# Attention scores of a transformer block: masked full-height operands become 32-row strips placed through a DRAM image

## The chip, the core and the metric

The kernel runs on one core of a Trainium2 chip. The metric is device time in microseconds (us) of one execution; a median over executions is given where there are several.

## What is computed

One block over 32 batches of 256 rows by 128: layer norm and causal attention with 16 heads of width 8, then layer norm, RMS norm and a mixture of 8 experts of which each row takes 2. Cut to what matters here:

```python
Q = (x @ W_Q.T).reshape(b, s, H, HD).transpose(0, 2, 1, 3)      # K, V alike; H = 16, HD = 8
attn = jnp.einsum('bhqd,bhkd->bhqk', Q, K) / jnp.sqrt(jnp.float32(HD))
bias = slopes[:, None, None] * rel[None, :, :]                   # slope per head times min(k - q, 0)
attn = jnp.where(causal[None, None], attn + bias[None], -jnp.inf)
attn = jax.nn.softmax(attn, axis=-1)
out = jnp.einsum('bhqk,bhkd->bhqd', attn, V)
return out.transpose(0, 2, 1, 3).reshape(b, s, d) @ W_O.T
# then x = x + that; the experts: acc + w_e * ((silu(xf @ W1a + b1a) * (xf @ W1b + b1b)) @ W2 + b2)
```

## The kernel before

It has two parts. **Part A** (to about 780 us) does the attention and picks the experts of each row; **part B** runs the 39 expert slots and adds up. The change is in part A, and in how part B's weights are loaded meanwhile.

Part A is a software pipeline written out by hand: `schedule` calls `iteration(i, h, even)` on every engine, for i from -2 to NB + 3 and the two halves h = 0 and 1; i from 6 to NB - 5 runs in a hardware loop over two batches. One pass of `iteration` is called a half here. In half (i, h) TensorE makes, for one of the two head groups of 8 heads, the **scores for the maxima** of batch i + 1 (`scores_for_max`, tile s1, query rows on the partitions) and the **scores for the exponential** of batch i (`scores_for_exp`, tile s2, key rows on the partitions), each in three rounds u = 0, 1, 2 of two PSUM banks. VectorE reduces s1 to maxima (`maxima`), splits them in a high and a low part (`split_maxima`), TensorE transposes these, ScalarE copies them to `maxT`, and SP places them by DMA in rows of the query operand, so that s2 already has the maximum subtracted; ScalarE's `Exp` writes `pk0` and `pk1`, and `weigh_values` multiplies by the values with the sum of weights as a ninth column. Further work of a half: normalising and transposing the input, `values`, the normalised output (`weighted_values`), its transposes and the output projection, and the router, split over a pair of batches (`pick`, `scaled_rows`, `places_of_rows`, `send_rows`).

The operands of the scores stand in 32 rows per head, four heads on 128 partitions: 8 rows each of high and low parts, and rows for the bias and the maximum. `project` makes all rows by a matmul with constants (L798) and one with the weights (L799), two channels for the keys and two for the queries in every half; ScalarE casts them to `hi` (L460, L484); `stack` (L539) puts high and low rows together as `ks` and `qs`. One matmul makes the scores of up to four heads at once: the stationary side has all four heads (128 rows), the moving side is `km` or `qm`, which has, for each head, its own 32 rows and zeros elsewhere. VectorE copies `km` (`masked_keys`, L547, four copies a half), GpSimd copies `qm` (`masked_queries`, L372, four a half). Behind each scores matmul a bf16 matmul with the identity adds the causal mask (L812, L817, L829, L835).

What sets the order is the program of each engine: an engine takes its instructions in the order of `iteration`, and semaphores make it wait. `weigh_values` comes in two pieces, one at a half's end (c = 0) and one at the next half's start (c = 1). SP issues four small DMAs `qm<-maxT` per half (L328). At the start SP issues the loads in one go, all of the experts' weights among them.

## Time and profile before

| | |
|---|---|
| median of 3 runs | 1240.35 us (1239.26 to 1241.06) |
| the profiled execution: its own time, its span | 1238.6 us, 1236.7 us |
| TensorE busy / VectorE / ScalarE / GpSimd | 1092.5 / 928.1 / 558.2 / 528.3 us |
| mean granted TensorE clock | 0.957 |
| last half of part A with scores for maxima and exponential | ends near 747 us |

The span runs from the first to the last instruction; about 2 us lie around it. Busy time is the union of the instructions' spans on an engine, and a matmul's record includes its way through the array, so a busy TensorE is not one that streams all the time.

### The profile page before, as it was taken

Reading aid. Unit: us, or ns where it says so; the run is one execution under the profiler, and the core shown is the slowest. Engines: PE = TensorE matmul, PEld = TensorE weight load, DVE = VectorE, ACT = ScalarE, POOL = GpSimd, SP = SyncE. Lnnn points to the kernel's source line nnn. Section 1 sums busy time; section 2 is a strip of 40 time slices with the busy share of each in tenths; the row PEclk is TensorE's granted clock in tenths of the full one; section 3 lists DMA queues with packets and bytes.
Section 4 is the critical chain, followed back from the end, with each engine's and each line's share of the span. In section 5 each row is a group of like instructions: output and inputs, shape, how many; then the busy total and the mean of one; then the engine's idle time right before and its main releaser. Section 6 shows DMA issues by size and latency. Waiting matters only on the chain. (4 is left out here: it accounts for less than half of the span.)

```text
span 1236.7 us, 27399 instructions
## 1 busy us (share of the span) xinstructions
PE 1092.5 (88%) x7876; PEld 774.7 (63%) x7877; DVE 928.1 (75%) x2357; ACT 558.2 (45%) x1054; POOL 528.3 (43%) x724
## 2 busy tenths in 40 slices
PE   4899999999999999999999997169999999999940
PEld 2566655655655655655555654158888888888840
DVE  5888888989989989989889985346656565665628
ACT  1455544544544544544544543034444444444425
POOL 4223254454454454554554553504334433443330
PEclk9899999999999999999999998579999999999985
DMA  9100000000000000000000000241121112111129
GB/s 311 75 3 3 3 20 7 15 19 3 17 19 3 17 19 1 19 19 1 19 19 2 20 21 19 78 159 57 54 60 54 56 55 59 54 56 54 43 96 337
DMA packets 48888, 60.18 MB, mean 49 GB/s; under 512 B 7536, under 2 KB 37360, under 8 KB 48560
## 3 DMA queue, kind: packets, MB, share of 16 engines
q1 hardware_dynamic: 39760, 40.80, 10.5%
q0 software_dynamic: 9088, 18.89, 4.6%
q8 instruction: 20, 0.33, 0.1%
q14 instruction: 20, 0.16, 0.0%
HBM read 35.54 MB, written 27.12 MB: 51 GB/s over the span
## 5 line engine op out<-in xcount | busy, mean ns | idle before, releaser
L372 POOL TENSOR_SCALAR qm<-qs 32x512 fp32r<-32x512 f32 x256 | 160.7, 628 | 232.6 <-DVE qs L539 180.4
L1125 POOL DMA_INDIRECT expert_outputs<-ys,result_now x156 | 149.4, 958 | 246.3 <-DVE ys L1227 208.7
L562 DVE TENSOR_REDUCE negmax<-s 128x2 f32<-128x512 f32 (+1 forms) x384 | 245.2, 680 | 6.4 <-issue 2.9
L1262 PE MATMUL ab_ps<-xhl,w_now 128*128 128x512 f32 x936 | 236.1, 401 | 3.2 <-DVE w_now L1221 2.7
L1198 DVE SCALAR_TENSOR_TENSOR hT<-ab_ps,bias_now,sa 128x512 f32<-128x512 f32 x156 | 117.0, 750 | 105.3 <-ACT sa L1153 66.8
L1262 PEld LDWEIGHTS ab_ps<-xhl,w_now 128*128 128x128 f32 x936 | 171.4, 190 | 37.1 <-DVE w_now L1221 4.0
L1153 ACT ACTIVATE sa<-ab_ps,bias_now 128x512 f32<-128x512 f32 x156 | 107.6, 690 | 192.4 <-PE ab_ps L1262 189.2
L490 ACT ACTIVATE pk<-s 128x512 f32<-128x512 f32 x256 | 139.5, 599 | 42.3 <-PE s L835 42.2
L1283 PEld LDWEIGHTS y_psb<-w,hT 128*128 128x128 f32 x1248 | 145.2, 192 | 4.5 <-issue 1.4
L1283 PE MATMUL y_psb<-w,hT 128*128 x1248 | 145.7, 275 | 1.0 <-DVE hT L1198 1.0
L407 POOL DMA_INDIRECT expert_inputs<-xrows,slot_now x112 | 109.7, 980 | 45.8 <-issue 34.2
L547 DVE CAST km<-ks 32x512 fp32r<-32x512 f32 x256 | 117.3, 458 | 5.5 <-DVE slot_now L680 2.9
L832 PE MATMUL s<-qm,ks 128*128 128x512 f32 x256 | 116.3, 505 | 0.5 <-ACT pk L472 0.3
L815 PE MATMUL s<-km,qs 128*128 128x512 f32 x256 | 109.2, 485 | 0.6 <-DVE negmax L562 0.6
L456 ACT CAST maxT<-x 16x256 fp32r<-16x256 f32 x64 | 23.2, 362 | 175.1 <-PE x L907 175.1
L539 DVE SCALAR_TENSOR_TENSOR ks<-hi,cf,x 128x512 fp32r<-128x512 f32 x64 | 47.8, 747 | 46.7 <-ACT hi L460 46.7
L845 PE MATMUL x<-pk,va 128*32 128x256 f32 x1024 | 81.8, 391 | 0.0
L811 PE MATMUL s<-km,qs 128*128 128x512 f32 x128 | 63.5, 517 | 19.6 <-DVE negmax L562 17.0
L798 PE MATMUL x<-cb 128*128 128x256 bf16 x256 | 71.0, 277 | 8.3 <-issue 3.7
L799 PE MATMUL x<-xnT,wk 128*128 128x256 f32 x256 | 75.8, 392 | 0.0
L799 PE MATMUL x<-xnT,wq 128*128 128x256 f32 x256 | 74.0, 385 | 0.0
L817 PE MATMUL s<-cb 128*128 128x256 bf16 x256 | 72.7, 284 | 0.0
(146 smaller groups left out, 1923.7 us busy)
## 6 DMA issues: line engine op xcount, KB each, us to landing
xg<-expert_inputs SPq DMA_DIRECT2D x39, 264.0 KB, 2.8
yg<-expert_outputs SPq DMA_DIRECT2D x32, 256.0 KB, 4.1
w<-in_dram SPq DMA_DIRECT2D x3, 2048.0 KB, 14.3
qm<-maxT SPq DMA_DIRECT2D x256, 4.0 KB
out_dram<-xs SPq DMA_DIRECT2D x16, 256.0 KB, 4.1
xs<-in_dram SPq DMA_DIRECT2D x1, 3840.0 KB, 16.7
expert_outputs<-ys,result_now POOLq DMA_INDIRECT x156, 2.2
expert_inputs<-in_dram SPq DMA_DIRECT2D x8, 264.0 KB, 4.8
```

The source lines that it names most:

```text
L372: last = nc.gpsimd.tensor_scalar(qm[buf][32 * head:32 * head + 32, 2 * h:2 * h + 2, head, :], qs[32 * head:32 * head + 32, 2 * h:2 * h + 2 ...
L407: nc.gpsimd.indirect_dma_start(xs_dram, bass.IndirectOffsetOnAxis(slots[:, choice, t:t + 1], 0), rows[:, t, choice, :], None).then_inc(sca ...
L490: nc.scalar.activation(pk0[:, u - 1, 2 * b:2 * b + 2, :].rearrange("p h q -> p (h q)"), s2[:, b, :], ACT.Exp).then_inc(exp_ready, 1)
L547: last = nc.vector.tensor_copy(km[32 * head:32 * head + 32, 2 * p:2 * p + 2, head, :], ks[32 * head:32 * head + 32, par, 2 * p:2 * p + 2, :])
L562: reduce(dst, src, AX.X, ALU.max, negate=True).then_inc(max_ready, 1)
L799: last = nc.tensor.matmul(dst, w[:, ch, :], xnT[:, par, :], start=False, stop=True)
L815: nc.tensor.matmul(s1[:, b, :], qs[:, c, P:S], km[:, c, 2 * b:2 * b + 2, :], start=True, stop=False)
L832: nc.tensor.matmul(s2[:, b, :], ks[:, par, c, 0:P], qm[par][:, c, 2 * b:2 * b + 2, :], start=True, stop=False)
L1125: nc.gpsimd.indirect_dma_start(ys_dram, bass.IndirectOffsetOnAxis(result_now[:, 1 - s, t:t + 1], 0), ys[:, 1 - s, t, :], None).then_inc(y_ ...
L1198: stt(hT[:, s, c, :], ab_ps[c % 2][1][:, :], bias_now[:, s, FC + c:FC + c + 1], sa[:, c % 2, :], ALU.add, ALU.mult).then_inc(h_ready, 1)
L1262: last_i = nc.tensor.matmul(ab_ps[c % 2][ab][:, :], w1_now[:, s, wpart, ab, c * P:(c + 1) * P], xhl[:, s, xpart, :], start=m == 0, stop=m ...
L1283: last_i = nc.tensor.matmul(y_psb[o][:, t * D:(t + 1) * D], hT[:, o, c, t * P:(t + 1) * P], w2[:, bass.ds(e[0] * F + c * D, D)], start=c = ...
```

## The change

- The masked operands `km`, `qm` and their copies go. One tile `qk` holds, per parity of the batch, queries and keys, with head group g on the 32-row strip from row 32g: 24 rows of parts (`ROLES`), then rows for maximum and bias. A score matmul now takes one head: 26 or 28 rows of one strip, and 128 (u = 0) or 256 columns. The heads of two strips alternate, each strip writing its own bank.
- `project` is called once a batch (two matmuls, 128 rows, without the constants). ScalarE casts both to `hi` once a batch, VectorE subtracts for `lo` once a batch (`low_parts`). SP writes six blocks of `hi` and `lo` to a DRAM tensor `roles` and reads them back into the strips, two DMAs per half. The bias rows of the keys are loaded once, through a DRAM copy `key_rows`; a memset to 1 by GpSimd fills the rest.
- Order: the masks of both banks are matmuls ahead of the scores (`masks_for_max`, `masks_for_exp`), each kind directly ahead of its own scores; `both(u)` does s1 and then s2. `weigh_values` is one piece, at the start of the next half. The input of a batch is normalised one batch earlier (FIRST is -3), and its transposes stand one half earlier, at the end of h = 1. The transposes of the maxima stand behind all of `both(0)`.
- Loads: x comes in pieces of four batches, the experts' weights in pieces of 512 KB, one expert per iteration, from i = -2 on.
- The masks, exponentials and maxima keep their number and size. Four `qm<-maxT` DMAs a half become two.

Removed code is in the listing above; the new code, cut to its core (12 blanks of indentation less):

```diff
+ROLES = 24
+image = nc.dram_tensor("roles", [2, 2, ROLES, P // HD * S], fp32, kind="Internal").ap()
+keys_dram = nc.dram_tensor("key_rows", [NG, 4, NC * S], fp32, kind="Internal").ap()
...
-hi = sba("hi", [P, 2, 2, S], fp32r)
-qs = sba("qs", [P, NC, S], fp32r)
-ks = sba("ks", [P, 2, NC, S], fp32r)
-qm = [sba(f"qm{i}", [P, NC, NG, S], fp32r) for i in range(2)]
-km = sba("km", [P, NC, NG, S], fp32r)
+hi = sba("hi", [P, 2, S], fp32r)
+lo = sba("lo", [P, 2, S], fp32r)
+qk = sba("qk", [P, 2, 2, NC, S], fp32r)
 va = sba("va", [P, 2, NT, H, 32], fp32)
-negmax = sba("negmax", [P, NT, 2, NG], fp32)
...
+        if h == 0 and 1 <= i + 4 < NB // XB:
+            load_x((i + 4) * XB, XB, x_loaded[i + 4])
+        if h == 1 and 0 <= i + 2 < E:
+            for ab, src in enumerate((w1a_in, w1b_in)):
+                sp.dma_start(w1[:, i + 2, ab, :], src[i + 2]).then_inc(experts_loaded, 16)
...
+    def read_roles(n, par, p):
+        for b in range(2):
+            g = 2 * p + b
+            sp.dma_start(qk[32 * g:32 * g + ROLES, par, :, :, :].rearrange("r w c s -> r w (c s)").bitcast(fp32),
+                         image[par, :, :, g * NC * S:(g + 1) * NC * S].rearrange("w r x -> r w x")
+                         ).then_inc(qk_placed[p], 16)
...
+    def write_roles(n, par):
+        def block(which, part):
+            return image[par, which, HD * part:HD * part + HD, :].rearrange("r (a s) -> (r a) s", s=S)
+        sp.wait_ge(hi_ready, n + 1)
+        sp.sem_inc(turn_s, 1)
+        for p in range(2):
+            wait(sp, qk_placed[p], 32 * (n - 1))
+        sp.sem_inc(turn_s, 1)
+        sp.dma_start(block(0, 0), hi[:, 0, :].bitcast(fp32)).then_inc(image_written, 16)
+        sp.dma_start(block(1, 0), hi[:, 1, :].bitcast(fp32)).then_inc(image_written, 16)
+        sp.dma_start(block(0, 1), hi[:, 0, :].bitcast(fp32)).then_inc(image_written, 16)
+        sp.dma_start(block(1, 2), hi[:, 1, :].bitcast(fp32)).then_inc(image_written, 16)
+        sp.wait_ge(lo_ready, n + 1)
+        sp.sem_inc(turn_s, 1)
+        sp.dma_start(block(0, 2), lo[:, 0, :].bitcast(fp32)).then_inc(image_written, 16)
+        sp.dma_start(block(1, 1), lo[:, 1, :].bitcast(fp32)).then_inc(image_written, 16)
...
+        if h == 0 and within(i + 1):
+            sp.wait_ge(image_written, 96 * (i + 2))
...
+            wait(sp, s2_ps, 12 * i)
...
+            read_roles(i + 1, 1 - par, 1)
+        if h == 1 and within(i + 2):
+            sp.wait_ge(image_written, 96 * (i + 3))
...
+            wait(sp, s2_ps, 6 * (2 * i + 1))
...
+            read_roles(i + 2, par, 0)
...
+            sp.wait_ge(maxT_ready, 2 * i + 2 + h)
...
+            for b in range(2):
+                row = 32 * (2 * p + b) + ROLES + 2
+                sp.dma_start(qk[row:row + 2, buf, 0, :, :].bitcast(fp32),
+                             maxT[2 * NC * b:2 * NC * (b + 1), p, :].bitcast(fp32)
                              ).then_inc(max_placed[p], 16)
+        if h == 0 and within(i + 2):
+            write_roles(i + 2, par)
...
+        if h == 0 and within(i + 2):
+            act.wait_ge(proj_ps, i + 3)
+            wait(act, image_written, 96 * (i + 2))
+            nc.scalar.copy(hi[:, :, :].rearrange("p w s -> p (w s)"), X[1][:, :]).then_inc(hi_ready, 1)
...
+            if h == 1 and u == 1 and within(i + 1):
+                act.wait_ge(v_ps, i + 2)
+                nc.scalar.copy(va[:, 1 - par, :, :, 0:HD],
+                               X[3][:, S:2 * S].rearrange("p (t h d) -> p t h d", t=NT, h=H)).then_inc(v_ready, 1)
+        if h == 1 and within(i + 3):
+            act.wait_ge(xnT_ps, i + 4)
+            wait(act, v_ps, i + 2)
+            nc.scalar.copy(xnT[:, 1 - par, :].rearrange("d (p t) -> d t p", t=NT),
+                           X[2][:, 0:S].rearrange("d (t p) -> d t p", t=NT)).then_inc(xnT_ready, 1)
...
+    def low_parts(n):
+        dve.wait_ge(hi_ready, n + 1)
+        wait(dve, image_written, 96 * n)
+        tt(lo[:, :, :], X[1][:, :].rearrange("p (w s) -> p w s", w=2), hi[:, :, :].bitcast(fp32),
+           ALU.subtract).then_inc(lo_ready, 1)
...
-        if within(n_p):
-            stack(0, 0, par_p, p_p, g_p)
+        if h == 0 and within(i + 2):
+            low_parts(i + 2)
...
+    def project(par):
+        nc.tensor.matmul(X[1][:, 0:S], wq[:, :], xnT[:, par, :], start=True, stop=True)
+        nc.tensor.matmul(X[1][:, S:2 * S], wk[:, :], xnT[:, par, :], start=True, stop=True).then_inc(proj_ps, 1)
...
+    def mask(bank, pattern, u, half):
         if u == 0:
-            pe.wait_ge(km_ready, g + 1)
-            pe.wait_ge(stack_q, g + 1)
+            nc.tensor.matmul(bank, ident_bf, pattern, start=True, stop=False, skip_group_check=True)
+        else:
+            diag = bank.rearrange("p (c k) -> p c k", c=2)[:, :, half * P:half * P + P]
+            nc.tensor.matmul(diag, ident_bf, pattern[:, 0:2 * P], start=True, stop=False, skip_group_check=True)
...
+    def scores(bank, of, to, par, p, rows, u, done):
         if u == 0:
-            pe.wait_ge(max_placed[p], 64 * (i + 1))
+            spans = [(c, slice(0, P) if to else slice(P, S), slice(c * P, (c + 1) * P)) for c in range(NC)]
+        else:
+            spans = [(2 * u - 2 + j, slice(0, S), slice(j * S, (j + 1) * S)) for j in range(2)]
+        block = slice(0, P) if (u == 0) == bool(to) else slice(P, S)
+        for c, moving, columns in spans:
+            for b in range(2):
+                row = 32 * (2 * p + b)
+                last = nc.tensor.matmul(bank[:, b, columns], qk[row:row + rows, par, of, c, block],
+                                        qk[row:row + rows, par, to, c, moving], start=False,
+                                        stop=columns.stop == 2 * S, skip_group_check=True)
+                if columns.stop == 2 * S:
+                    last.then_inc(done, 1)
...
+    def weigh_values(g, p, par):
+        pe.wait_ge(exp_ready, 6 * g + 6)
...
+        def both(u):
+            if within(i + 1):
+                masks_for_max(g_m, u)
+                if u == 0:
+                    pe.wait_ge(qk_placed[h], 32 * (i + 2))
+                scores(s1, 0, 1, 1 - par, h, ROLES + 2, u, s1_ps)
+            if within(i):
+                masks_for_exp(g_e, u)
+                if u == 0:
+                    pe.wait_ge(max_placed[h], 32 * (i + 1))
+                scores(s2, 1, 0, par, h, ROLES + 4, u, s2_ps)
...
-            scores_for_max(g_m, h, 0)
+            pe.wait_ge(v_ready, i + h)
+            weigh_values(g_e - 1, 1 - h, par if h else 1 - par)
+        both(0)
...
             pe.wait_ge(split_done, g_e + 2)
-            wait(pe, stack_q, cap(g_p, HALVES))
+            wait(pe, maxT_ready, g_e + 1)
...
-        if within(i):
-            scores_for_exp(i, g_e, h, par, 0)
+        if h == 0 and within(i + 2):
+            wait(pe, on_ready, 2 * i - 2)
+            pe.wait_ge(xnT_ready, i + 3)
+            project(par)
...
-        if within(i + 1):
-            scores_for_max(g_m, h, 1)
-        if within(n_p):
-            wait(pe, maxT_ready, 2 * i + 2 + h)
-            project(1, par_p, p_p)
-        if within(i):
-            scores_for_exp(i, g_e, h, par, 1)
+        both(1)
...
-        if within(i + 1):
-            scores_for_max(g_m, h, 2)
-        if within(i):
-            scores_for_exp(i, g_e, h, par, 2)
-            pe.wait_ge(v_ready, i + 1)
-            weigh_values(g_e, h, par, 0)
+        both(2)
...
-            wait(pe, stack_k, cap(g_p + 1, HALVES))
+            pe.wait_ge(lo_ready, cap(i + 3, NB))
...
-        if h == 0 and within(i + 2):
-            pe.wait_ge(xn_ready, i + 3)
-            wait(pe, x1_ready, i - 1)
+        if h == 1 and within(i + 3):
+            pe.wait_ge(xn_ready, i + 4)
+            wait(pe, maxT_ready, cap(2 * i + 3, HALVES))
```

How the change moves instructions, at three places of the fourth batch's first half (h = 0). First **TensorE, from the scores for the maxima to the first scores for the exponential** (s: score banks; parts: maxima to be transposed; cb: masks and constants). Before:

```order
L811 MATMUL s<-km,qs 128x512 [waits max_ready,stack_q,km_ready]
L812 MATMUL s<-cb 128x512
L811 MATMUL s<-km,qs 128x512 [waits max_ready]
L812 MATMUL s<-cb 128x512
L907 MATMUL x<-cf,parts 16x128 [waits stack_q,split_done]
L907 MATMUL x<-cf,parts 16x128
L798 MATMUL x<-cb 128x256 [waits xnT_ready,on_ready,stack_k]
L799 MATMUL x<-xnT,wk 128x256
L798 MATMUL x<-cb 128x256
L799 MATMUL x<-xnT,wk 128x256
L828 MATMUL s<-qm,ks 128x512 [waits exp_ready,max_placed0]
```

and now, from the same point on:

```order
L779 MATMUL s<-cb 128x512 [waits max_ready] x2
L806 MATMUL s<-qk 128x128 [waits qk_placed0]
L806 MATMUL s<-qk 128x128 x7
L779 MATMUL s<-cb 128x512 [waits exp_ready] x2
L806 MATMUL s<-qk 128x128 [waits max_placed0]
L806 MATMUL s<-qk 128x128 x7
L893 MATMUL x<-cf,parts 16x128 [waits xnT_ready,maxT_ready,split_done]
L893 MATMUL x<-cf,parts 16x128
L773 MATMUL x<-xnT,wq 128x256 [waits xnT_ready,on_ready]
L774 MATMUL x<-xnT,wk 128x256
```

The transposes of the maxima, which start ScalarE's half, moved behind the first scores for the exponential, and sixteen one-head matmuls stand where four had stood.

Then **ScalarE, the whole first half** (maxT: transposed maxima; oT: weighted values; pk: exponentials; onT: transposed output). Before:

```order
L456 CAST maxT<-x 16x256 [waits max_placed1,maxT_ps]
L460 CAST hi<-x 128x512 [waits stack_k,proj_k]
L465 COPY oT<-x 128x512 [waits oq_ps,pv_ps]
L472 ACTIVATE pk<-s 128x512 [waits s2_ps,pv_ps]
L472 ACTIVATE pk<-s 128x512 [waits s2_ps]
L476 COPY onT<-x 128x256 [waits onT_ps]
L484 CAST hi<-x 128x512 [waits stack_q,proj_q]
```

and now:

```order
L466 CAST maxT<-x 16x256 [waits max_placed1,maxT_ps]
L471 COPY oT<-x 128x512 [waits oq_ps,pv_ps]
L477 ACTIVATE pk<-s 128x512 [waits s2_ps,pv_ps]
L477 ACTIVATE pk<-s 128x512 [waits s2_ps]
L482 CAST hi<-x 128x512 [waits image_written,proj_ps]
L485 COPY onT<-x 128x256 [waits onT_ps]
```

The first cast to `hi` moved behind two exponentials, the second is gone (in h = 1 both are).

And **VectorE, from the first maxima on** (negmax: maxima; xn: normalised input). Before:

```order
L562 TENSOR_REDUCE negmax<-s 128x4 [waits s1_ps]
L539 SCALAR_TENSOR_TENSOR ks<-hi,cf,x 128x512 [waits s2_ps,hi_k]
L524 TENSOR_SCALAR xn<-xs,mean_var,rstd 128x128 [waits xnT_ps,rstd_ready]
L524 TENSOR_SCALAR xn<-xs,mean_var,rstd 128x128
L562 TENSOR_REDUCE negmax<-s 128x2 [waits s1_ps] x2
L547 COPY km<-ks 32x2x256 [waits s1_ps,stack_k]
L547 COPY km<-ks 32x2x256 x3
L539 SCALAR_TENSOR_TENSOR qs<-hi,cf,x 128x512 [waits qm_ready,s1_ps,hi_q]
```

and now:

```order
L548 TENSOR_REDUCE negmax<-s 128x4 [waits s1_ps]
L534 TENSOR_TENSOR lo<-x,hi 128x512 [waits image_written,hi_ready]
L526 TENSOR_SCALAR xn<-xs,mean_var,rstd 128x128 [waits xnT_ps,rstd_ready]
L526 TENSOR_SCALAR xn<-xs,mean_var,rstd 128x128
L548 TENSOR_REDUCE negmax<-s 128x2 [waits s1_ps] x2
```

The copies and `qs` are gone; what waits for `hi` stays ahead of the second maxima.

## Rows read from the trace of the kernel before

**Rows 1.** The page, part 1: busy us of each engine
```profile
PE 1092.5 (88%) x7876; PEld 774.7 (63%) x7877; DVE 928.1 (75%) x2357; ACT 558.2 (45%) x1054; POOL 528.3 (43%) x724
```

**Rows 2.** Windows: stretch, its us, busy us per engine, PEclk, DMA share, GB/s
```profile
40.00:45.00 5.00, 5.00 (x16) 2.66 (x14) 2.48 (x5) 1.40 (x3) 1.02 (x2) 0.50 0.03 6
...
400.00:600.00 200.00, 189.47 (x1472) 116.05 (x1473) 177.83 (x493) 97.09 (x201) 102.15 (x151) 1.00 0.05 14
```

**Rows 3.** Timeline of ScalarE: maxT, once a half (start us, us, operation)
```profile
41.53 0.36 ACT L456 CAST maxT<-x 16x256 fp32r<-16x256 f32 x1 [6.38 <-PE x L907]
...
203.21 0.36 ACT L456 CAST maxT<-x 16x256 fp32r<-16x256 f32 x1 [2.80 <-PE x L907]
...
670.15 0.36 ACT L456 CAST maxT<-x 16x256 fp32r<-16x256 f32 x1 [2.59 <-PE x L907]
...
747.23 0.36 ACT L456 CAST maxT<-x 16x256 fp32r<-16x256 f32 x1 [2.25 <-PE x L907]
```

**Rows 4.** The page, part 5: the copies that go
```profile
L372 POOL TENSOR_SCALAR qm<-qs 32x512 fp32r<-32x512 f32 x256 | 160.7, 628 | 232.6 <-DVE qs L539 180.4
...
L547 DVE CAST km<-ks 32x512 fp32r<-32x512 f32 x256 | 117.3, 458 | 5.5 <-DVE slot_now L680 2.9
```

**Rows 5.** Timeline of TensorE's matmuls, a half near 400 us
```profile
401.06 0.39 PE L907 MATMUL x<-cf,parts 128*16 128x128 f32 x2
...
402.53 0.58 PE L828 MATMUL s<-qm,ks 128*128 128x512 f32 x1
...
402.99 0.58 PE L828 MATMUL s<-qm,ks 128*128 128x512 f32 x1
...
406.74 0.48 PE L815 MATMUL s<-km,qs 128*128 128x512 f32 x1
...
407.10 0.48 PE L815 MATMUL s<-km,qs 128*128 128x512 f32 x1
...
408.36 0.64 PE L845 MATMUL x<-pk,va 128*32 128x256 f32 x8
408.81 0.40 PE L848 MATMUL x<-pk,va 128*32 128x128 f32 x8
409.15 0.66 PE L974 MATMUL x<-cf,oT 128*128 128x128 f32 x4
```

**Rows 6.** Timeline of weight loads (PEld)
```profile
408.36 0.16 PEld L845 LDWEIGHTS x<-pk,va 128*32 128x32 f32 x8
...
422.07 0.97 PEld L862 LDWEIGHTS x<-wg,xfT 128*128 128x128 f32 x8 [0.53 <-ACT xfT L503]
```

**Rows 7.** Timeline of ScalarE, the same half
```profile
401.56 0.36 ACT L456 CAST maxT<-x 16x256 fp32r<-16x256 f32 x1 [2.79 <-PE x L907]
...
403.48 0.59 ACT L465 COPY oT<-x 128x512 f32<-128x512 f32 x1
403.95 1.10 ACT L472 ACTIVATE pk<-s 128x512 f32<-128x512 f32 x2
```

**Rows 8.** Timeline of VectorE, the same half
```profile
403.71 0.75 DVE L539 SCALAR_TENSOR_TENSOR ks<-hi,cf,x 128x512 fp32r<-128x512 f32 x1 [0.64 <-ACT hi L460]
...
404.89 1.28 DVE L562 TENSOR_REDUCE negmax<-s 128x2 f32<-128x512 f32 x2
...
409.46 0.42 DVE L589 TENSOR_TENSOR xs<-x,xs 128x256 f32 x1
...
410.87 1.26 DVE L562 TENSOR_REDUCE negmax<-s 128x2 f32<-128x512 f32 x2
```

**Rows 9.** Timeline of the start, all engines
```profile
6.52 0.43 SPq L309 DMA_DIRECT2D bg<-in_dram  x1
...
10.88 0.75 DVE L691 TENSOR_SCALAR wg<-wg,ln_w 128x8 f32<-128x8 f32 x1 [1.90 <-DMA bg<-in_dram]
...
20.09 0.47 PE L811 MATMUL s<-km,qs 128*128 128x512 f32 x1 [2.58 <-DVE qs L539]
```

**Rows 10.** One line: SP's issues of the placed maxima (ns min/median/max)
```profile
L328 SPq DMA_DIRECT2D qm<-maxT x256: 595/609/802, 31.9 to 749.6; - x128
```

More of the change, by code:

```diff
@@ L790, in _ @@
                 pe.wait_ge(wb_scaled, 1)
-                def project(q, par, p):
-                    w, const = ((wk, const_k), (wq, const_q))[q]
-                    for c in range(2):
-                        ch = 2 * p + c
-                        dst = X[1 + q][:, c * S:(c + 1) * S]
-                        nc.tensor.matmul(dst, const[:, ch, :], pos_rows, start=True, stop=False)
-                        last = nc.tensor.matmul(dst, w[:, ch, :], xnT[:, par, :], start=False, stop=True)
-                    last.then_inc(proj_q if q else proj_k, 1)
```

350 lines of the change are left out of this document (118 added, 232 removed).

## The prediction

> **What bounds the kernel now.** I read the busy times first [rows 1]: TensorE is busy for 88% of the span, VectorE for 75%; ScalarE and GpSimd are not near. Then the stretches [rows 2]: in the steady state of part A TensorE is busy for 189.47 of 200 us, VectorE for 177.83, ScalarE for 97.09, at a granted clock of 1.00. Part B (from about 800 us) is not touched, so everything turns on how long a half of part A lasts. The transposed maxima come once a half and serve as its clock [rows 3]: 40 halves from 203.21 to 670.15, **11.67 us each**; 62 halves from 41.53 to 747.23, 11.38 each; so the other 22, without a full router, take (705.7 - 466.9) / 22 = 10.85 each. Two engines are nearly full, so a half can shrink only if both lose work, and if no wait takes the place of the work.
>
> **Work that goes.** Per half: four `km` copies on VectorE (0.458 us) and four `qm` copies on GpSimd (0.628) [rows 4], and the two `stack` operations of 0.75 [rows 8], for which one `lo` of the same size comes per batch. VectorE loses 4 x 0.458 + 2 x 0.75 - 0.5 x 0.75 = 2.95 us a half, TensorE three quarters or more of its projections, ScalarE one and a half casts of 0.59. GpSimd's loss is worth nothing by itself: it is half idle. By busy time alone VectorE would need 177.83 / 200 x 11.67 - 2.95 = 7.4 us a half. That is not the forecast, because the new order makes the engines wait for each other in the first half of each batch.
>
> **What the strips cost TensorE.** A pair of scores and mask now starts every 0.46 us (512 + 512 columns) or 0.36 us (512 + 256) [rows 5], so 256 columns cost 0.10 to 0.11. Columns stay the same in number, but 4 matmuls of 512 columns per round become 8 of 128 (u = 0) or 4 of 256 each for s1 and s2, every one with weights of its own. A 128-column fp32 load with a matmul of 8 columns comes every (0.97 - 0.19) / 7 = 0.11 us [rows 6]: that is the price of such a load where nothing hides it. The trace has no row strips; the nearest is the four column strips of `weigh_values`: eight loads start within 0.05 us, and eight matmuls take 0.45 us, where one after the other they would take four times as long [rows 5, 6]. So strips of different columns load and stream side by side, and I take the same of two strips of rows. Then a round costs: u = 0, four steps of 0.11 and the last 0.05 of streaming, 0.48 us; u = 1 or 2, one exposed load and two steps, 0.32 us. If the two strips shared one load path, it would be 0.9 and 0.53. The change between full array and strips costs about 0.1 us: 408.81 to 409.15 is 0.34 for 0.21 of streaming [rows 5]; it now comes four times a round. The Trainium skill (TensorEngine Tiling (Array Packing), Key Properties) states that a change of tiling mode drains TensorE; the trace agrees, with about 0.1 us. The skill's TensorE: Matmul & The Clock Gate, Packing small matmuls, has four row strips at 3.07 times the rate of one, loads of differing row groups overlapping; by it the strips cost as I take them.
>
> **The first half of a batch, followed through** (0 is the start of `weigh_values`). TensorE: `weigh_values` in one piece, twice 0.45 + 0.22, and a change, 1.43; two masks of 512 columns 0.45, 1.88; change and scores, 2.47 for s1; change, masks, change, scores, 3.61 for s2; change 3.71, transposes of the maxima. From their start to `maxT` on ScalarE it is 0.50 us now (401.06 to 401.56) [rows 5, 7], so `maxT` starts at 4.21. `oT` follows at 4.49, two exponentials (0.51 apart, 1.10 for both) from 4.96 to 6.06 [rows 7], and only then the cast to `hi`, 5.94 to 6.53. VectorE has long done its first maxima (s1 comes at 2.83, 1.28 for two, 4.1) and stands until `hi` has come: **2.5 us idle**. Then `lo` and xn at today's spacing of `ks` and xn, 1.18 us (403.71 to 404.89), then two maxima [rows 8]: 6.65, 7.83, and the second ends at 9.11. TensorE can mask the second bank of the last round only then: 9.16, masks, change, scores to 9.70, the same for s2 with 0.75 to 10.45. A score's record is 0.48 us for 512 columns [rows 5], so about 0.3 or 0.37 for 128 or 256, and 0.1 goes by to the consumer; so ScalarE begins the last exponentials at 10.81 and ends at 11.91. The next half begins with `weigh_values`, which now waits for all six: **11.96 us**. TensorE's transposes of `oT` (0.6 us) lie in between, and don't fill that wait. VectorE's `add_attention` (409.46 to 410.87, 1.41) ends at 10.43, its last maxima at 11.7: beside the path.
>
> **The second half.** It is alike to 4.21, without `hi`, so VectorE goes on at once. ScalarE ends its first exponentials at 6.06, TensorE's second s2 round at 6.65, ScalarE's second pair is 7.01 to 8.1, the third s2 round ends at 8.69, and the last exponentials at 10.15: **10.2 us** in odd batches. In even ones the router stands behind: transposes of rows, of `oT`, of xn (to 10.05), then on ScalarE the copies xnT and xfT, the latter like `oT` [rows 7], to 11.2, then 0.97 us of router [rows 6]: **12.25 us**. In odd batches the first half has one `pick` operation of about 0.25 us on the path: 12.2. Mean of the four: (11.96 + 12.25 + 12.2 + 10.2) / 4 = **11.65 us, against 11.67**. The gain is gone: VectorE's 2.95 us turn into waiting for `hi`, and TensorE's into waiting for exponentials.
>
> **The other terms.** Without a router the pair is 11.96 + 10.2, 11.08 each, against 10.85: 22 x 0.23 = +5 us. The steady 40 halves: -1 us. SP: an issue takes 0.61 us [rows 10]. Per batch 8 become 14 (4 maxima, 4 reads, 6 writes), 8.5 us of 22; writes go from 6.6 to about 10.2 in the first half, reads from 1.1 in the second, and they are wanted at the next batch's first scores, some 6 us after landing even if each DMA needs 3 us: hidden, at 0; without that slack it would be up to 2 to 3 us a batch, 90 us. The maxima placed behind them are wanted a half later: 0. **The start**: VectorE can begin 4.4 us after the issue of the last small load (6.52 to 10.88) [rows 9]. Now SP has 8 loads first, waits for the key rows (8.3, issued at 4.5 and landing as the small loads do), places them with 8 issues of 0.61, and only then issues the 6 small loads, to 16; VectorE begins at about 20.3, 9.4 us later. From there to the first scores it was 9.2 us (10.88 to 20.09) [rows 9]; the path by `hi`, six writes, landing and two reads is 13. That is +13, of which the shorter first halves give back 1: +12 us; between +6 (small loads not waited for) and +18. **Sum** on the profiled execution's own time: 1238.6 + 12 + 5 - 1 = 1254.6. That execution lies 1.8 us under the median of 1240.35, so the median would be 1256; I say **1255 us**. A measurement of this kernel can tell about 0.2% (2.5 us) from no change.
>
> **Rivals.**
> *The strips are cheaper* (faster). If the weights are fetched ahead over the change of mode and a step costs its columns alone, a round costs 0.21 us instead of 0.48 and 0.32. On the path lie both first rounds and the last round of s1 and s2, or of s2: 2 x 0.27 + 2 x 0.11 = 0.76, with 0.1 for a cheaper change 0.86 us a half; 62 x 0.86 = 53, which gives 1202 us. For it: eight loads start within 0.05 us [rows 6]. Against: these loads are of 32 columns, not of 128, and their first starts only with the first matmul, at 408.36, so none was fetched ahead over a change. In part true, it gives 1202 to 1238.
> *The strips don't overlap* (the change does not do what it says). Loads go one by one at 0.11: both first rounds +0.43 each, the last two +0.21 each, 1.28 us a half, 62 x 1.28 = 79: 1334 us. For it: 128-column loads at 0.11 each are all that the trace shows [rows 6]. Against: the column strips.
> *The clock falls.* TensorE gets gaps of 1.3 us and 1.0 us in each first half. From 40 to 45 us, behind the halting start, the granted clock was 0.50 although TensorE was busy for all 5 us [rows 2]; in the steady state it was 1.00, and the gaps here stay short. If it fell for a quarter of part A, the 5 us of TensorE on the path would double there: 62 x 1.25 = 78, 1333 us.
>
> **How the numbers follow.** My forecast, strips side by side and the path by `hi`, has 0.50: its own range is 1235 to 1275, by +-0.25 us a half and the bounds of the start, of which 0.10 lies on the faster side, 0.07 within 0.2% and 0.33 on the slower. Cheaper strips 0.23, all faster. Strips one by one 0.18, clock 0.09, both slower. That makes faster 0.33, same 0.07, slower 0.60. The range takes in the cheaper strips down to 1190 and the lower half of the two slow cases up to 1325; about 0.17 is left out.
>
> **What would show it.** Right: `maxT` every 11.6 us; VectorE idle for some 2.5 us in each first half, released by ScalarE's `hi`; TensorE waiting at `weigh_values` for exponentials; first scores near 33 us instead of 20.09; eight score matmuls of u = 0 in about 0.48 us, two by two. Wrong: score matmuls 0.11 us apart one by one (0.9 us for eight); waits for `qk_placed`, that is for DMA, in the steady state; a granted clock under 1.00 between 200 and 650 us; halves under 11 us with no wait for `hi`.

## The result, and the profile after

The changed kernel takes **1410.72 us** (median, 1402.64 to 1421.43) against 1240.03 for the kernel before on the same chip: ratio **1.1381** (95%: 1.1302 to 1.1461), slower by 170 us. The forecast was 1255, the range ended at 1325. The ratios here and below leave out executions over 1.5% above the fastest of their kernel, which happened in one kernel only. The profiled execution took 1413.26 us, its span is 1411.4.

The page of the kernel after, parts 1 and 2 (busy us; tenths in 40 slices):

```profile
PE 1204.6 (85%) x8516; PEld 836.3 (59%) x8517; DVE 727.5 (52%) x2004; ACT 499.9 (35%) x958; POOL 356.5 (25%) x468
...
PEclk9868856667667778788787676755999999999995
```

VectorE lost 200 us of work [rows 1], as forecast; TensorE shows 112 us *more* than before, although it has less to do. The PEclk row says why: in part A it stands at 5 to 8 tenths. By stretch (us, busy us of PE, PEld, DVE, ACT, POOL, then PEclk, DMA share, GB/s):

```profile
100.00:300.00 200.00, 183.38 (x1374) 110.94 (x1372) 98.80 (x304) 68.35 (x146) 30.92 (x51) 0.72 0.29 90
300.00:500.00 200.00, 185.09 (x1352) 112.21 (x1352) 102.31 (x334) 67.06 (x143) 43.69 (x68) 0.69 0.22 65
500.00:700.00 200.00, 176.93 (x1394) 108.67 (x1393) 105.30 (x335) 70.81 (x152) 44.42 (x65) 0.79 0.23 69
```

Before, the same column was 1.00 with TensorE busy for 189.47 of 200 us [rows 2]. Where the time came from is read off `maxT`, once a half, in the timeline of ScalarE after:

```profile
52.74 0.36 ACT L466 CAST maxT<-x 16x256 fp32r<-16x256 f32 x1 [4.57 <-PE x L893]
...
446.73 0.36 ACT L466 CAST maxT<-x 16x256 fp32r<-16x256 f32 x1 [5.19 <-PE x L893]
446.99 0.57 ACT L471 COPY oT<-x 128x512 f32<-128x512 f32 x1
447.47 1.06 ACT L477 ACTIVATE pk<-s 128x512 f32<-128x512 f32 x2
448.44 0.56 ACT L482 CAST hi<-x 128x512 fp32r<-128x512 f32 x1
...
912.79 0.36 ACT L466 CAST maxT<-x 16x256 fp32r<-16x256 f32 x1 [6.59 <-PE x L893]
```

The first row is the one that answers to 41.53 [rows 3]: the start costs +11.2 us. Then 62 halves last (912.79 - 52.74) / 62 = 13.87 us instead of 11.38, **+154 us**; behind the last `maxT` follow 498.6 us instead of 489.5, +9. The sum is 174.7, the difference of the spans.

TensorE's matmuls in the trace after, from the end of one half through the first half that follows, at full clock up to 450 us and at half clock from 451:

```profile
444.51 0.66 PE L806 MATMUL s<-qk 26*128 26x128 f32 x8
445.10 0.60 PE L779 MATMUL s<-cb 128*128 128x512 bf16 x2
...
446.23 0.39 PE L893 MATMUL x<-cf,parts 128*16 128x128 f32 x2
...
447.84 0.50 PE L806 MATMUL s<-qk 26*128 26x256 f32 x4
448.28 0.59 PE L782 MATMUL s<-cb 128*128 128x256 bf16 x2
...
451.02 0.39 PE L782 MATMUL s<-cb 128*128 128x256 bf16 x1 [1.00 <-DVE negmax L548]
...
451.94 0.79 PE L806 MATMUL s<-qk 26*128 26x256 f32 x4
...
455.17 1.08 PE L819 MATMUL x<-pk,va 128*32 128x256 f32 x8
```

Eight strips of 128 columns and the change of mode take 445.10 - 444.51 = 0.59 us, four of 256 take 0.44; `maxT` starts 0.50 us after its transposes; `hi` 1.71 us after `maxT` (5.94 - 4.21 = 1.73 in the forecast). The forecast had 0.58, 0.42, 0.50 and 1.73. From 451 on the same matmuls take 0.79 instead of 0.50 us, and the weighing 1.08 instead of 0.64. The windows of the same stretch show it as a clock that goes between its two levels, 1.2 GHz (0.50) and 2.4 GHz (1.00), several times in a batch:

```profile
446.00:451.00 5.00, 3.99 (x30) 2.68 (x28) 2.37 (x6) 3.62 (x8) 3.36 (x4) 1.00 0.28 94
451.00:457.00 6.00, 5.65 (x40) 3.17 (x44) 3.70 (x12) 1.09 (x2) 0.00 (x0) 0.50 0.53 161
458.00:464.00 6.00, 5.40 (x45) 3.18 (x44) 4.40 (x15) 2.55 (x6) 0.91 (x2) 1.00 0.01 3
465.00:474.00 9.00, 8.05 (x56) 5.34 (x54) 1.91 (x8) 1.95 (x4) 0.00 (x0) 0.50 0.19 44
```

The fall at 451 follows TensorE's wait of 1.00 us; the fall at 465 follows 6 us in which it was busy for 5.40, its waits 0.2 to 0.4 us each. VectorE's wait for `hi` is there too, in its timeline after:

```profile
449.12 0.69 DVE L534 TENSOR_TENSOR lo<-x,hi 128x512 fp32r<-128x512 f32 x1 [2.63 <-ACT hi L482]
```

**The theories.** *W*: waits lower the clock. *S*: strips do, since they use a quarter of the array's rows. The third, *K*, was that other kinds of matmul (transposes, column strips) do. A fourth, *B*, came out of the runs.

### The profile page after: what moved, and what is told of

It reads as the page before. It is cut to its first block and busy times, and to the rows that moved or that the text cites. A ratio compares the mean times of both kernels' runs of the same rounds, so it can differ in the third digit from the quotient of the medians.

```text
span 1411.4 us, 27516 instructions
## 1 busy us (share of the span) xinstructions
PE 1204.6 (85%) x8516; PEld 836.3 (59%) x8517; DVE 727.5 (52%) x2004; ACT 499.9 (35%) x958; POOL 356.5 (25%) x468
## 5 line engine op out<-in xcount | busy, mean ns | idle before, releaser
L806 PE MATMUL s<-qk 26*128 26x128 f32 (+3 forms) x2048 | 253.4, 352 | 8.8 <-DMA qk<-roles 8.8
L806 PEld LDWEIGHTS s<-qk 26*128 26x128 f32 (+1 forms) x2048 | 172.6, 221 | 136.5 <-issue 117.0
L491 ACT ACTIVATE pk<-s 128x512 f32<-128x512 f32 x256 | 138.9, 595 | 173.9 <-PE s L806 172.3
L782 PE MATMUL s<-cb 128*128 128x256 bf16 x512 | 132.1, 314 | 58.0 <-DVE negmax L548 32.5
L819 PE MATMUL x<-pk,va 128*32 128x256 f32 x1024 | 133.1, 609 | 10.4 <-issue 4.7
L782 PEld LDWEIGHTS s<-cb 128*128 128x128 bf16 x512 | 45.7, 103 | 110.1 <-DVE negmax L548 43.7
L779 PE MATMUL s<-cb 128*128 128x512 bf16 x256 | 94.8, 458 | 1.0 <-DVE negmax L548 1.0
L822 PEld LDWEIGHTS x<-pk,va 128*32 128x32 f32 x1024 | 50.1, 169 | 53.4 <-issue 51.2
L822 PE MATMUL x<-pk,va 128*32 128x128 f32 x1024 | 79.8, 400 | 0.0
L477 ACT ACTIVATE pk<-s 128x512 f32<-128x512 f32 x128 | 67.7, 575 | 0.8 <-PE s L806 0.8
L534 DVE TENSOR_TENSOR lo<-x,hi 128x512 fp32r<-128x512 f32 x32 | 22.1, 691 | 87.4 <-ACT hi L482 79.5
```

The costliest lines, as they stand in the source:

```text
L491: nc.scalar.activation(pk0[:, h, b, 2 * u - 2:2 * u, :].rearrange("p c q -> p (c q)"), s2[:, b, :], ACT.Exp).then_inc(exp_ready, 1)
L782: nc.tensor.matmul(diag, ident_bf, pattern[:, 0:2 * P], start=True, stop=False, skip_group_check=True)
L806: last = nc.tensor.matmul(bank[:, b, columns], qk[row:row + rows, par, of, c, block], qk[row:row + rows, par, to, c, moving], start=False, ...
L819: nc.tensor.matmul(X[0][32 * c:32 * c + 32, b * S:(b + 1) * S], va[:, par, 0, first_head + c, :], pk0[:, p, b, c, :], start=True, stop=False)
L822: last = nc.tensor.matmul(X[0][32 * c:32 * c + 32, b * S + P:(b + 1) * S], va[:, par, 1, first_head + c, :], pk1[:, p, b, c, :], start=Fal ...
```

## The experiments

### The kinds of matmul by themselves

A bench with nothing of the kernel's computation: stretches of one kind of matmul each, and before each stretch 140 of full height with 256 columns.

```diff
+                for n in range(360):
+                    mm(ps[n % 2][:, 0:256], xr[:, P * (n % 2):P * (n % 2) + P], xr[:, 512:768], start=True, stop=True)
...
+                for n in range(360):
+                    for b in range(2):
+                        mm(ps[b][:, 256 * (n % 2):256 * (n % 2) + 256], xr[64 + 32 * b:90 + 32 * b, P * (n % 2):P * (n % 2) + P], xr[64 + 32 * b:90 + 32 * b, 512:768], start=True, stop=True)
```

> A kernel that leaves out the whole computation and only runs TensorE through stretches of some 30 to 40 us, each behind 15 us of full-height matmuls: full-height matmuls of 256 columns, strips of 26 rows (256 and 128 columns), masks and strips mixed, fp32 transposes, column strips, full-height or strip matmuls with a wait of about 1 us every 4 and every 2 us, full-height ones of 64 columns. Theory W (waits lower the clock): the granted clock stays 1.00 in every stretch without waits, strips included, and falls towards 0.50 where a wait stands every 2 or 4 us, alike for strips and full height. Theory S (strips count for less): the strip stretches fall to 0.50 although TensorE is busy all the time, the full-height one stays at 1.00. Theory K (kinds such as transposes and column strips count for less): these stretches fall. Besides: two strips side by side start every 0.055 us at 256 columns if they overlap fully.

Its windows: full height; strips of 256 columns; of 128; full height with a wait behind each 4 us of work; behind each 2 us; full height with 64 columns:

```profile
20.00:40.00 20.00, 20.00 (x169) 20.00 (x168) 0.00 (x0) 0.00 (x0) 0.00 (x0) 1.00 0.00 1
100.00:160.00 60.00, 60.00 (x560) 59.78 (x557) 0.00 (x0) 0.00 (x0) 0.00 (x0) 0.50 0.01 1
190.00:250.00 60.00, 60.00 (x563) 59.88 (x562) 0.00 (x0) 0.00 (x0) 0.00 (x0) 0.50 0.00 1
440.00:480.00 40.00, 34.33 (x261) 33.08 (x262) 0.00 (x0) 4.97 (x9) 0.00 (x0) 0.96 0.00 1
510.00:550.00 40.00, 29.89 (x226) 27.20 (x224) 0.00 (x0) 8.81 (x15) 0.00 (x0) 1.00 0.00 0
780.00:840.00 60.00, 60.00 (x283) 60.00 (x283) 0.00 (x0) 0.00 (x0) 0.00 (x0) 0.50 0.00 1
```

Busy for 29.89 of 40 us at full height: 1.00. Busy for all 60 us with strips: 0.50. That is what S says. K fails: from 330 to 370 us (transposes) and from 380 to 420 (column strips) the clock stayed at 1.00. The last row goes beyond S: full height with 64 columns, where a load of weights takes most of the time, is at 0.50 as well.

Two more stretches matter. The first is masks and strips in turn, without any wait, from 268 us on; the second is where the waits at full height begin:

```profile
280.00:290.00 10.00, 10.00 (x81) 5.49 (x82) 0.00 (x0) 0.00 (x0) 0.00 (x0) 1.00 0.01 2
300.00:310.00 10.00, 10.00 (x49) 4.97 (x48) 0.00 (x0) 0.00 (x0) 0.00 (x0) 0.50 0.01 2
...
440.00:450.00 10.00, 8.58 (x57) 8.40 (x58) 0.00 (x0) 1.26 (x3) 0.00 (x0) 0.83 0.00 0
```

Masks and strips together held 1.00 for 26 us and then ran at 0.50 to their end, so no wait is needed for a fall. And W is not dead: the waits came out at 0.71 us, not at the 1 us that was meant, and those left the clock at 1.00; but the first one, at 438.66, lasted 2.05 us, and about 3 us at half clock followed it, with full-height work on both sides. That one fall is the 0.96 of the window above. So W fails for waits of 0.71 us and holds for one of 2.05.

### Shorter waits, or idle work in them

The first kernel moves the low parts behind the second maxima. The second puts idle full-height matmuls (bf16, 256 columns) ahead of the weighing (7) and of the last round (9 in first, 3 in second halves). The third has both.

```diff
-                    if h == 0 and within(i + 2):
-                        low_parts(i + 2)
                     pick(2)
...
                         maxima(g, 1)
+                    if h == 0 and within(i + 2):
+                        low_parts(i + 2)
```
```diff
+                def fill(n):
+                    for m in range(n):
+                        nc.tensor.matmul(X[0][:, 0:S], ident_bf, causal[:, 0:S], start=True, stop=True)
```

> The changed kernel with VectorE's subtraction for lo moved behind the second maxima, so that VectorE no longer stands idle for hi and TensorE no longer waits 1.0 to 1.3 us for those maxima. If the clock stayed at 1.00 the first halves would be about 1.8 us shorter than my 11.96, that is 62 x 0.9 us less than 1255: about 1200 us. Theory W: the longest wait goes, the granted clock in part A rises from 0.73 well towards 1.00, and the time falls from 1411 by more than the 55 us of the path, to 1200 to 1300 us. Theory S: the clock stays near 0.73 or below, the time falls by some 50 us at most, to 1350 to 1400 us.

> The changed kernel with idle work on TensorE in its waits: bf16 full-height matmuls of 256 columns into a bank that is overwritten unread (7 ahead of the weighing of values in each half, 9 or 3 ahead of the third round). Nothing else differs. Theory W: the gaps are filled, the clock stays at 1.00 in part A, and the time falls to 1240 to 1290 us (my 1255 and what the fill costs where it doesn't fit its gap). Theory S: the fill is some 15% of TensorE's time, the clock rises a little, the time stays above 1350 us.

> Both edits together. Theory W: clock 1.00 in part A, time 1190 to 1260 us. Theory S: little less than the late lo alone.

Measured: 1301.46 us (ratio 1.049, 1.0433 to 1.0546), 1334.33 (1.0759, 1.0734 to 1.0784) and 1312.57 (1.0569, 1.0522 to 1.0615). The clock over the whole span went from 0.795 to 0.839, 0.903 and 0.892. All three ranges of W and all three of S are missed, the first of W's by 1.5 us. Shorter waits raise the clock and full-height work raises it, with the strips untouched: neither W nor S alone. An idle matmul costs 0.11 us of TensorE, and with all of them both edits together were slower than the low parts alone.

### Strips alone, waits alone

Four kernels, all of one part. The kernel before has each head's data in a strip of its own with zeros around it, so its scores can be made as strips without touching anything else.

Its base, both banks' masks first and the full-height scores behind:

```diff
-                            nc.tensor.matmul(s1[:, b, :], qs[:, c, 0:P], km[:, c, :, 0:P], start=True, stop=False)
-                            last = nc.tensor.matmul(s1[:, b, :], ident_bf, causal, start=False, stop=True)
+                            nc.tensor.matmul(s1[:, b, :], ident_bf, causal, start=True, stop=False, skip_group_check=True)
...
+                    for b in range(2):
+                        if u == 0:
+                            c = 2 * p + b
+                            last = nc.tensor.matmul(s1[:, b, :], qs[:, c, 0:P], km[:, c, :, 0:P], start=False, stop=True,
...
```

> The kernel before, with one thing of the new order: both banks get their masks first and the score matmuls behind them, still full height, 512 columns, masked data. Every theory: granted clock 1.00 from 100 to 700 us. The second bank is now awaited before the first bank's scores, so up to 0.3 us a half: 1240 to 1260 us. It is the base for the run with strips in this kernel.

The same with strips:

```diff
+                    for k in range(4 if u == 0 else 2):
+                        for b in range(2):
+                            r = slice(32 * b, 32 * b + 32)
+                            if u == 0:
+                                c = 2 * p + b
+                                last = nc.tensor.matmul(s1[:, b, P * k:P * k + P], qs[r, c, 0:P], km[r, c, b, 0:P],
...
```

> The kernel before with both banks' masks first, and its scores as row strips of 32 rows: per round 8 matmuls of 128 columns or 4 of 256, alternating between two strips and two banks. It leaves out the heads of strips 2 and 3 (those of strips 0 and 1 stand in their place); masked copies, transfers and waits are all kept. Theory S (strips count for less towards the clock than full-height matmuls): the granted clock falls below 0.90 between 100 and 700 us though TensorE is as busy as before, and the time is 1290 us or more. Theory W (waits alone lower it): clock 1.00, because TensorE has no more gaps than in the run with masks first, and the time within 15 us of that run.

The kernel before with a longer wait:

```diff
-                    pe.wait_ge(exp_ready, 2 * (3 * g + 2 + c))
+                    pe.wait_ge(exp_ready, 6 * g + 6)
```

> The kernel before, with full-height scores; only the first part of the weighing of values waits for all six exponentials of its half instead of four. TensorE so gets a gap of about 1.3 us in every half, as long as the largest ones of the changed kernel. Both theories: the half grows by about 1.0 us, 64 halves, about 1300 us. Theory W: the granted clock falls below 0.90 between 100 and 700 us and the time goes over 1340. Theory S: the clock stays at 1.00 and the time is 1280 to 1315.

The kernel after with full-height matmuls on a constant tile in the strips' place:

```diff
-                            last = nc.tensor.matmul(bank[:, b, columns], qk[row:row + rows, par, of, c, block],
-                                                    qk[row:row + rows, par, to, c, moving], start=False,
+                            last = nc.tensor.matmul(bank[:, b, columns], still[:, 0:P],
+                                                    still[:, 0:columns.stop - columns.start], start=False,
...
```

> The changed kernel with the same order, waits and transfers, but each of its strip matmuls is one of full height, of the same columns, on a constant tile: the scores themselves are left out (a constant stands in their place), and they can't run two by two. A u = 0 round then costs TensorE 0.9 us instead of 0.6, the others about 0.5 as now. Theory S: the granted clock is 1.00 from 100 to 900 us, halves last 11.7 to 12.4 us, and the time is 1250 to 1310 us, a hundred under the changed kernel although TensorE has more work. Theory W: the waits for hi and the exponentials are the same, so the clock stays at 0.8 or lower and the time is 1400 us or more.

Measured: masks first 1241.41 us (1.0007, 0.9997 to 1.0017); strips 1263.95 (1.0185, 1.0164 to 1.0205); longer wait 1264.46 (1.0192, 1.0175 to 1.021); **full height in the kernel after 1256.82 us** (1.0141, 1.0123 to 1.0159). One window of each of the last three, in this order:

```profile
300.00:500.00 200.00, 186.58 (x1797) 121.51 (x1813) 176.76 (x499) 98.47 (x201) 95.83 (x144) 1.00 0.04 12
```
```profile
300.00:500.00 200.00, 182.53 (x1439) 113.75 (x1454) 174.10 (x492) 96.56 (x199) 95.48 (x144) 1.00 0.04 12
```
```profile
300.00:500.00 200.00, 166.88 (x1649) 135.83 (x1664) 127.00 (x418) 82.89 (x179) 52.06 (x80) 1.00 0.28 81
```

The strips alone missed what S had said: the clock stays at 0.99 to 1.00 from 100 to 700 us. They cost 22 us against matmuls of 512 columns, more than the 15 us that W allowed. The longer wait alone leaves the clock at 1.00 too; but its waits came out shorter than the 1.3 us that were expected, and cost 24 us instead of 60, so it is a weak case against W (waits of TensorE: in total, times, longest, in us):

```profile
PE x L845 <- ACT pk L490: 35.2, 45, 0.8
...
PE x L845 <- issue: 16.6, 19, 0.9
```

The last one is the main finding. TensorE is busy for 167 of 200 us, fewer than in any other run of a whole kernel, all waits of the changed order are there, and the clock is 1.00 (0.99 from 100 to 300 and from 500 to 700 us). The kernel after had 185 busy us at 0.69. The longest waits are as in the kernel after:

```profile
443.36 0.28 PE L784 MATMUL s<-cb 128*128 128x256 bf16 x1 [1.15 <-DVE negmax L550]
```

The exchange changes three things at once: 128 rows instead of 26 or 28, one matmul after another instead of two side by side, and constant data. In the bench strips and full height read the same data, and only the strips fell, so the data is not the cause there. Rows and one-by-one are not told apart by any run. The exchange hardly changes TensorE's own time: a u = 0 round of s1 takes 1.06 us instead of 1.13, of s2 1.29 instead of 1.13, each of four later ones 0.70 instead of 0.75, 0.1 us a half less in sum, 7 us in 62. So of 1410.7 - 1256.8 = 154 us, **147 to 154 are the clock**, and the rest of the kernel costs what is left. Its halves, from ScalarE's timeline of this run:

```profile
404.78 0.36 ACT L468 CAST maxT<-x 16x256 fp32r<-16x256 f32 x1 [4.56 <-PE x L895]
...
415.14 0.36 ACT L468 CAST maxT<-x 16x256 fp32r<-16x256 f32 x1 [4.28 <-PE x L895]
...
427.02 0.36 ACT L468 CAST maxT<-x 16x256 fp32r<-16x256 f32 x1 [4.56 <-PE x L895]
...
438.91 0.36 ACT L468 CAST maxT<-x 16x256 fp32r<-16x256 f32 x1 [5.47 <-PE x L895]
...
450.99 0.36 ACT L468 CAST maxT<-x 16x256 fp32r<-16x256 f32 x1 [4.57 <-PE x L895]
```

10.36 us (odd batch, second half), 11.88 (even, first), 11.89 (even, second, with the router) and 12.08 (odd, first); the prediction had 10.2, 11.96, 12.25 and 12.2.

The Trainium skill (TensorE: Matmul & The Clock Gate, Part 1) says the clock follows how busy TensorE has been recently. Taken as TensorE's busy share, these runs disagree: 83% busy at full height held 1.00, 93% with strips gave 0.69, and strips at 100% gave 0.50. The measurements decide: what TensorE is busy with counts.

### Both together, and what they cost

Theory B: strips and waits each take from the full-height work that holds the clock, and in these kernels only together they take too much. The kernel before with the strips and the longer wait (the two diffs above):

> The kernel before with both edits that each left the granted clock at 1.00 alone: its scores as strips (the heads of strips 2 and 3 left out, those of strips 0 and 1 in their place) and the weighing of values waiting for all six exponentials. Theory B (only strips together with waits, and too little full-height work between them, lower the clock): it falls below 0.90 between 100 and 700 us, and the time goes over 1320 us. If the two only add, as by their own delays, the clock stays at 1.00 and the time is 1264 + 24 = 1288, within 10 us. TensorE keeps its projections here, so a smaller fall than in the changed kernel would still speak for B.

The kernel after with full height and the late low parts (two diffs from above):

> The changed kernel with full-height constant score matmuls (the scores left out) and the low parts behind the second maxima. If the clock was the whole loss, this shows what the wait for hi costs at full clock: granted clock 1.00 and the first halves 1.0 to 1.6 us shorter than with full height alone, 1205 to 1235 us against 1256.8. If the wait for hi costs nothing at full clock (something else ends the half), the time stays within 8 us of 1256.8.

The complete kernel after with the late low parts, and the transposes of the maxima ahead of the s2 part of the first round:

```diff
                             scores(s1, 0, 1, 1 - par, h, ROLES + 2, u, s1_ps)
+                        if u == 0:
+                            maxima_transposed()
                         if within(i):
                             masks_for_exp(g_e, u)
```

> The changed kernel, complete, with the low parts behind the second maxima and the transposes of the maxima ahead of the second half of the first round (before the masks and scores for the exponentials). The exponentials then find ScalarE free of the two copies: TensorE's waits of 0.9 us in a half for the exponentials shrink. Theory B: with fewer waits the granted clock rises over the 0.84 of the low parts alone, and the time falls from 1301 to 1230 to 1285 us. If strips alone held the clock down, it stays at 0.84 and the gain is at most 20 us.

And with idle matmuls in second halves:

```diff
+                        if h == 1 and u > 0 and within(i):
+                            wait(pe, oT_ready, g_e)
+                            fill(4 if u == 1 else 4)
                         if within(i):
                             masks_for_exp(g_e, u)
...
+                        if h == 0:
+                            wait(pe, oT_ready, g_e - 1)
+                            fill(7)
                         pe.wait_ge(v_ready, i + h)
```

> The same with idle full-height matmuls of 256 columns in the second halves only: 4 ahead of the masks for the exponentials of both later rounds and 7 ahead of the next weighing of values (1.6 us of filling in each second half, partly in its waits). Theory B: the granted clock in 100 to 800 us is 0.97 or more, first halves stay at 10 us, second ones are 12 to 12.6, the time is 1215 to 1260 us. If fillings cost TensorE more than the clock gives back, it is slower than the run without them.

Measured: strips with the wait **1390.85 us** (1.1215, 1.1189 to 1.1242) where the two alone add up to 1288; full height with late low parts 1202.3 (0.9698, 0.9675 to 0.972); early transposes 1260.06 (1.0194, 1.0139 to 1.0248); with filling **1223.41 us** (0.9857, 0.9819 to 0.9895), faster than the kernel before. The window of strips with the wait:

```profile
300.00:500.00 200.00, 178.20 (x1558) 113.77 (x1570) 152.13 (x425) 86.91 (x176) 89.04 (x136) 0.91 0.04 12
```

Its waits of TensorE, in total, times, longest (us):

```profile
PE x L860 <- ACT pk L490: 52.8, 45, 1.3
...
PE x L860 <- issue: 24.3, 19, 1.3
```

That is 77 us ahead of the weighing, against 52 (35.2 + 16.6) in the run with the wait alone: at most 25 of the 103 us by which this run is over the sum. The rest is the clock: a mean of 0.91 is 18% of some 850 us at half clock, which loses up to 77. The mean just misses "below 0.90", the time is over 1320. So the two edits do not simply add, as B says. One rival stays open: with strips the waits also grew, to about 1.17 us in every half, and no run has waits of that length in every half at full height; the nearest is the kernel after at full height, with 1.15 us once a batch and no fall. The clock fell less here than in the kernel after. That one also lost most of its full-height projections, but what these are worth to the clock no run shows. The wait for `hi` cost 54.5 us at full clock (1256.8 - 1202.3), 1.7 us a batch, a little more than the 1.0 to 1.6 expected.

### Busy or full height

The same kernel with the fillings cut to 32 rows; with fillings at the start also (50 in the wait for the first strips, 4 ahead of early rounds); and this second one, fillings at the start included, with 2, 2 and 4 instead of 4, 4 and 7.

```diff
-                        nc.tensor.matmul(X[0][:, 0:S], ident_bf, causal[:, 0:S], start=True, stop=True)
+                        nc.tensor.matmul(X[0][:, 0:S], ident_bf[0:32, :], causal[0:32, 0:S], start=True, stop=True)
```
```diff
+                            if isinstance(i, int) and i < 1 and (i < 0 or u > 0) and within(i + 1):
+                                wait(pe, oT_ready, g_e)
+                                fill(50 if i < 0 and h == 0 and u == 0 else 4)
```

> The kernel that reached 1223 us, with each idle filling matmul cut to 32 rows: a strip at the same place, of the same 256 columns. TensorE is as busy as there. If busyness in the waits is what holds the clock, it stays at 0.97 or more between 100 and 700 us and the time is within 10 us of 1223. If it takes full-height work (theory B), the clock is no higher than the 0.77 to 0.96 of the run without fillings, and the time is 1260 us or more.

> The kernel that reached 1223 us, and fillings at the start too: 50 full-height matmuls while TensorE waits for the first strips from DRAM (nearly 10 us idle), and 4 ahead of each round of maxima scores up to the first batch's end. If the slow start (granted clock 0.50 from 38 to 78 us) is of the same cause, the clock there is 0.9 or more and the time 1208 to 1218 us. If it is not, the time stays within 5 us of 1223.

> The same with 2, 2 and 4 fillings in each second half instead of 4, 4 and 7, 0.8 us instead of 1.6. If half the filling is enough, the clock stays at 0.97 or more and the time is 5 to 25 us under the run with all of them, up to 0.4 us for each of the second halves; if not, the clock falls between 0.87 and 0.95 and the time is 1225 to 1250 us.

Measured: strips as filling 1265.14 us (1.0214, 1.0197 to 1.0231); fillings at the start 1241.28, the median of ten executions that lie around 1226 and around 1243 (six of them are in the ratio, 0.9927, 0.9895 to 0.9959); half of the fillings 1225.05 (0.9875, 0.9831 to 0.9919). Two windows of full-height fillings, then the same two with strips:

```profile
300.00:400.00 100.00, 91.61 (x929) 61.60 (x940) 66.60 (x222) 44.33 (x91) 27.91 (x46) 0.97 0.28 82
400.00:500.00 100.00, 92.90 (x926) 62.49 (x937) 63.51 (x202) 45.11 (x93) 34.06 (x48) 0.97 0.30 89
```
```profile
300.00:400.00 100.00, 92.52 (x910) 58.27 (x908) 64.28 (x211) 44.27 (x91) 25.14 (x38) 0.93 0.28 83
400.00:500.00 100.00, 92.09 (x909) 57.80 (x906) 64.37 (x214) 43.27 (x90) 28.01 (x46) 0.93 0.27 79
```

TensorE is equally busy and issues the same matmuls at the same places; 32 rows instead of 128 in the idle ones cost 42 us. So busyness alone is not what the filling gives. One point of the expectation missed: with strips as filling the clock was 0.93 here, above the 0.84 and 0.91 of the run without filling in these windows, so strips may count for something, but the time didn't gain. Half of the fillings held the clock as well (0.98 and 0.97) and made a half 10.85 us (51.70 to 724.49, 62 halves) instead of 11.06. It is 5 to 25 us faster than its own base, the run with fillings at the start, as expected, but no faster than 1223.41, as it has the later start of that base (3 us). The fillings at the start did no good: the clock from 50 to 100 us was 0.66, not 0.9, and `maxT` there came 4 us later. Why part A starts with 40 us at half clock stays open. The clock column does not always show this stretch: in the run with strips as filling it says 1.00 from 30 to 50 us, while four strips of 256 columns take 0.79 us there, the time of half clock.

## Why the prediction was wrong

*What held.* The strips load and stream two by two: 0.59 and 0.44 us with the change of mode, forecast 0.58 and 0.42. The Trainium skill (TensorE: Matmul & The Clock Gate, Part 3: Packing small matmuls), from which the prediction took that loads of differing row groups overlap, agrees with these two numbers. Cheaper strips and strips one by one are both out. `lo` waits 2.63 us for `hi` (forecast 2.5), and VectorE's gain turns into waits. SP and the DMAs stay hidden: no wait for `qk_placed` in the steady state. The two gaps of TensorE in a first half, forecast as 1.3 and 1.0 us, are 1.15 and 0.62 at full height. The start is +11.2 (forecast +12), partly by luck, as two errors cancel: VectorE begins at 15.29 us, not 20.3, because the eight issues of key rows began 0.9 us earlier and took 0.33 us each, not 0.61, and VectorE began 2.9 us behind the last small load's issue, not 4.4; from there to the first scores, at 31.69 instead of 33, it is 16.4 us and not 13. Judged by the run at full height, the kernel after would have taken 1257 to 1264 us at full clock; the sum said 1255.

*What failed* is the sentence "in the steady state it was 1.00, and the gaps here stay short". The sum took every duration at full clock, and the rival *the clock falls* got 0.09 and "a quarter of part A at half clock", 78 us. It fell for about half of it: means of 0.72, 0.69 and 0.79 are 56, 62 and 42% of the time at 0.50, and the price was about 150 us, twice the rival's. The prediction asked only whether TensorE would have gaps, and the same gaps with full-height scores leave the clock at 1.00. It did not ask what the replaced matmuls were: full-height scores of 512 columns became strips of 26 or 28 rows, and three quarters of the projections went. And no row before could show a strip's effect on the clock, so this cost should have had wide bounds on the slow side: from nothing to all of TensorE's path at half clock.

*The rest of the 170 us* is what the prediction named. With full height the second `maxT` comes at 50.58 us (+9 against 41.53), 62 halves last 11.43 us each (+3 in sum), and behind the last one at 758.95 follow 493.9 of 1252.9 us (+4); forecast +12 and +4.

## What to carry to other kernels

Packing small contractions into row strips saves data movement and costs TensorE little by itself (22 us of 1241 here), but the full-height matmuls that it replaces also held the clock. Before such a change, look at how much full-height streaming is left between the waits, and put a range on the slow side for the clock. Order the work so that waits shrink first, and only then fill: here two moved steps gave 150 us and some 15 idle matmuls a batch another 37, which made the strips faster than the kernel before (1223 against 1241 us).

## What the runs showed of the hardware

- Two strips of 26 rows, busy all the time, ran at a granted clock of 0.50 for 60 us on end; full height with waits of 0.71 us, busy for 75%, at 1.00.
- At full height, one wait of 2.05 us was followed by about 3 us at 0.50.
- Masks of full height and strips in turn, without any wait, ran at 1.00 for 26 us and then at 0.50.
- Full-height matmuls of 64 columns, one after another, also ran at 0.50.
- Strips of 32 rows, mixed with more full-height work, ran at 1.00 (kernel before with strips, 186.58 of 200 us busy).
- Two edits that cost 23 and 24 us alone cost 150 together.
